# Attention with a feed-forward part on one core: where DVE makes a block's output shift, and which engine normalises the fourth output block

**Profile.** How to read it: one execution, slowest core, us unless ns; L and a number is a source line. 1 busy time by engine, 2 the same in 40 slices (tenths; PEclk the granted TensorE clock), 3 DMA queues, 4 the chain that set the end, 5 groups by cost and what they waited for, 6 DMA issues and landing times.

```text
span 1520.1 us, 49366 instructions
## 1 busy us (share of the span) xinstructions
PE 1504.5 (99%) x21992; PEld 1112.2 (73%) x21992; DVE 1344.9 (88%) x1422; ACT 1194.8 (79%) x2206; POOL 349.5 (23%) x349
## 2 busy tenths in 40 slices
PE   8999999999999999999999999999999999999997
PEld 3344678888888888787677887878877777775475
DVE  5569999999999999999999999999999999998596
ACT  3338888888888888888888888888888888888854
POOL 2600222132211311132213211042212000000176
PEclk9999999999999999999999999999999999999999
DMA  7723111121112110121112111211111212000143
GB/s 237 242 100 131 32 23 24 23 78 23 23 23 78 23 18 10 20 79 23 23 23 78 23 23 23 69 17 18 23 23 23 37 23 37 2 3 2 29 93 101
DMA packets 62260, 72.48 MB, mean 48 GB/s; under 512 B 36512, under 2 KB 46496, under 8 KB 60256
## 3 DMA queue, kind: packets, MB, share of 16 engines
q1 hardware_dynamic: 61504, 68.94, 19.1%
q10 hardware_dynamic: 544, 0.39, 0.1%
HBM read 28.55 MB, written 13.11 MB: 27 GB/s over the span
## 4 chain that ended last, share of the span: by engine, by line
PE 90%; DVE 3%; POOL 3%; SPq 1%; issue 1%; DMA 1%; ACT 0%; POOLq 0%; DVEq 0%; ACTq 0%
PE ring_ps L561 29%; PE score_ps L650 28%; PE pv_ps L594 28%; PE score_ps L538 3%; POOL xz L1054 1%; SPq L467 1%; POOL rstd L988 1%; PE pv_ps L538 1%; POOL k_stack L995 1%; DVE stats L1185 1%; PE score_ps L548 1%; DVE tile_max L1146 0%; DVE rope L1249 0%; DVE rope L1261 0%; DMA w_qk_s<-w_first 0%
## 5 line engine op out<-in xcount | busy, mean ns | idle before, releaser
L1146 DVE TENSOR_REDUCE tile_max<-ring_ps 128x1 f32<-128x1024 f32 x1024 | 1209.2, 1217 | 128.6 <-PE ring_ps L561 123.7
L819 ACT ACTIVATE probs<-score_ps 128x512 f32<-128x512 f32 x2048 | 1110.4, 598 | 204.0 <-PE score_ps L650 145.9
L650 PE MATMUL score_ps<-q_stack,k_stack 99*32 99x512 bf16 x8192 | 886.9, 380 | 0.5 <-ACT probs L819 0.5
L561 PE MATMUL ring_ps<-k_stack,q_stack 96*32 96x512 bf16 x8192 | 740.4, 379 | 0.7 <-DMA q_stack<-rope 0.5
L594 PE MATMUL pv_ps<-probs,v_aug 128*32 128x512 f32 x4096 | 588.0, 592 | 0.0
L650 PEld LDWEIGHTS score_ps<-q_stack,k_stack 99*32 99x32 bf16 x8192 | 421.2, 95 | 144.7 <-issue 81.4
L561 PEld LDWEIGHTS ring_ps<-k_stack,q_stack 96*32 96x32 bf16 x8192 | 406.7, 97 | 159.8 <-issue 107.2
L594 PEld LDWEIGHTS pv_ps<-probs,v_aug 128*32 128x32 f32 x4096 | 223.2, 111 | 13.1 <-ACT probs L819 0.3
L930 POOL TENSOR_TENSOR neg_cuts<-neg_max,zeros 128x16 bf16<-128x16 f32 x31 | 6.8, 220 | 603.6 <-DVE neg_max L1120 603.6
L923 POOL TENSOR_TENSOR v_aug<-v_all,b_v_s 128x256 f32<-128x256 f32 x32 | 23.3, 729 | 236.7 <-PE pv_ps L594 217.0
L943 POOL TENSOR_TENSOR ctx_part<-ctx_turn,recip 128x256 f32<-128x256 f32 x32 | 20.4, 637 | 237.3 <-DVE recip L1174 237.3
(11 more groups left out here) (109 smaller groups left out, 551.8 us busy)
## 6 DMA issues: line engine op xcount, KB each, us to landing
qk_raw<-probs SPq DMA_DIRECT2D x28, 256.0 KB, 3.7
rope<-qk_raw SPq DMA_DIRECT2D x7, 1024.0 KB, 4.8
rope<-qk_raw SPq DMA_DIRECT2D x14, 512.0 KB, 6.8
q_stack<-rope SPq DMA_DIRECT2D x31, 192.0 KB, 3.7
k_stack<-rope SPq DMA_DIRECT2D x31, 192.0 KB, 4.2
xz<-x_tok SPq DMA_DIRECT2D x2, 2048.0 KB, 12.3
q_stack<-rope SPq DMA_DIRECT2D x31, 128.0 KB, 3.7
k_stack<-rope SPq DMA_DIRECT2D x31, 128.0 KB, 3.7
```

The costliest lines, as they stand in the source:

```text
L561: mm = pe.matmul(ring_ps[k % 2][g:g + VCOLS, c * TOK:(c + 1) * TOK], q_stack[0:ROWS, buf, qt * P + g:qt * P + g + VCOLS], k_stack[0:ROWS, ...
L650: mm = pe.matmul(score_ps[n % SCORE_BANKS][g:g + VCOLS, :], k_stack[0:ROWS_M, h % STACKS, kt * P + g:kt * P + g + VCOLS], queries[:, j], s ...
L819: act.activation(probs[:, kt % 2, j, :], score_ps[n % SCORE_BANKS][:, :], ACT.Exp, scale=SCALE).then_inc(exps_done, 1)
L1146: dve.reduce_max(tile_max[:, h % 2, unit // 2, unit % 2:unit % 2 + 1], slot[:, :], AX.X)\
```

**Starting point.**

| | before |
|---|---|
| median of 3 runs | 1521.96 us (1521.3 to 1522.94) |
| profiled execution: its time, its span | 1521.88 us, 1520.1 us |
| PE busy | 1504.5 us, 99% |
| DVE busy | 1344.9 us, 88% |
| ACT busy | 1194.8 us, 79% |
| POOL busy | 349.5 us, 23% |
| mean granted TensorE clock | 0.998 |

**Computes.**

```python
def _layernorm(x, axis=-1, eps=1e-05):
    m = jnp.mean(x, axis=axis, keepdims=True)
    v = jnp.var(x, axis=axis, keepdims=True)
    return (x - m) / jnp.sqrt(v + eps)

x = _layernorm(x + _L0_attn_ref(x, ...), axis=-1)      # attention with rope, 16 heads
x = _layernorm(x + _L0_ffn_ref(x, ...), axis=-1)

# _L0_ffn_ref, with x_prev the tokens moved on by one:
xr = mu_r * x + (1.0 - mu_r) * x_prev
xk = mu_k * x + (1.0 - mu_k) * x_prev
r = sigmoid(einsum('btc,dc->btd', xr, W_r))
k = einsum('btc,dc->btd', xk, W_k)
out = r * einsum('btc,dc->btd', square(relu(k)), W_v)
```

**Change tried.** Block 3 joins the blocks that ACT normalises. In DVE's program the shift of block n-1 now stands between the two halves of `finish` of block n, for n from 4 to 6, ahead of the statistics of block n; the shift of block 6 stands between the first two gate products of block 7. ACT's loop is unchanged in text and now runs `finish_tiles` from block 3 on; POOL's loop normalises three blocks.

```diff
-POOL_OUT = BLOCKS
+POOL_OUT = BLOCKS - 1
...
-            for n in range(POOL_OUT, END):
-                halves(finish, n)
+            for n in range(BLOCKS, END):
+                finish(n, 0)
+                shift_out((n - 1) * TPB, n * TPB, n)
+                finish(n, 1)
                 halves(block_stats, n)
-                shift_out(n * TPB, (n + 1) * TPB, n + 1)
...
             first = END * TPB
             gate_tile(0)
+            shift_out((END - 1) * TPB, END * TPB, END)
             gate_tile(1)
```

**After the run.** Run time stayed within half a per cent, down by 0.2%.

Over 19 runs the changed kernel takes 1519.06 us (1518.36 to 1521.71), the kernel before 1522.13 us (1521.3 to 1522.99): 3.07 us less, a ratio of 0.998 (95% interval 0.9974 to 0.9986).

The account below looks back on a forecast made before the run. DVE, no longer held by POOL, is then bound by TensorE: the fourth gate product moves from 1514.00 to about 1511.0, the chain behind unchanged, 2.97 us off 1521.96; predicted 1519.0 us, range 1518.2 to 1519.9.

Parts of the forecast that it names:

- TensorE runs without a gap and gains nothing; the gain is in the tail behind it: Last 30 us: TensorE runs gapless until its last value product ends at 1510.86, then a serial tail to 1520.1.
- The forecast sum: Tail from the fourth gate product on: 1514.00 becomes 1511.0, the chain behind it unchanged, 2.97 us off 1521.96.
- Until the first gate product of block 7, 3.03 us after its value, DVE waits for POOL: Block 7's start: value there at 1508.27, gated at 1511.30; until then DVE waits for POOL's 1/sqrt of block 6.
- The first gate product of block 7 runs at its value, and the fourth 2.70 us later: Block 7 on DVE: first gate product at about 1508.3, fourth at about 1511.0, just behind its value at 1510.86.
- The shift behind the first gate product finds its input ready: Shift of block 6 on DVE, after block 7's first gate product: no wait, as POOL's inverse is ready near 1508.6.
- POOL's freed 4.83 us are part of what brings this: Block 4's round trip was longer because POOL still normalised block 3 for 4.83 us; the change takes that from POOL.
- The way to slower, near 1523 us: Block 3's shift waits for POOL until about 1493.1; POOL 5 us later would stall TensorE about 4 us; slower 0.03.
- ACT's four more tiles fall into its waits: On ACT, which takes over block 3: its four more tiles fall into its waits; no size given.

**Why the prediction was right, and what it left open.**

The forecast was 1519.0 us, the measured time 1519.06 us. The main cause of the gain is that DVE no longer stands idle in front of the next block's gate products (value times gate) while POOL makes the 1/sqrt for a shift, the bias with which ACT normalises a block: from 1480 us to the end DVE waited 8.6 us for POOL before and 2.3 us after. With the instructions left in their old order and only this wait taken away, by making the shifts with a factor that was ready long before, the kernel took 1519.33 us beside 1522.01 us before. The gain is smaller than the waits that went: DVE was 3.03 us late at block 7's first value, and once it has caught up with TensorE nothing more is to be won.

That forecast and measurement agree to 0.1 us is in part luck. The interval of the ratio, 0.9974 to 0.9986, spans a gain of 2.1 to 4.0 us, and the forecast started from a median of three runs, 1521.96 us, where 19 runs gave 1522.13 us. The steps hold up one by one in the trace, but for two that are marked below:

- *TensorE runs without a gap and gains nothing; the gain is in the tail behind it.* Right: neither trace shows a wait of TensorE from 1480 us on. From TensorE's last value product to the end of the span it was 9.24 us before and 6.23 us after, 3.0 us less, and the medians differ by 3.07 us. The forecast sum was 2.97 us.
- *Until the first gate product of block 7, 3.03 us after its value, DVE waits for POOL.* Too simple: the row of block 6's shift shows a wait of 1.40 us. For the rest DVE was still at block 6, late by the waits of the blocks ahead. The prediction names those waits too, so its sum does not suffer.
- *The first gate product of block 7 runs at its value, and the fourth 2.70 us later.* Right: 0.04 us behind its value, and 2.69 us from the first to the fourth.
- *The shift behind the first gate product finds its input ready.* Right, but narrowly: it shows no wait and takes 0.15 us, and POOL's 1/sqrt had ended 0.14 us before it began (1509.22 and 1509.36 us).
- *POOL's freed 4.83 us are part of what brings this.* The prediction put the two halves of the change, POOL's relief and the moved shifts, into one sentence and did not part them. The runs do. With the shifts moved and block 3 left on POOL the kernel took 1518.8 us (ratio 0.9979, interval 0.997 to 0.9988), the whole gain; with block 3 on ACT and the shifts left in place it took 1521.02 us (0.9996, 0.9987 to 1.0004), no gain that can be told from none. (The second also gives DVE a fourth wait; what the relief would bring without that is not shown.) POOL's work on block 3 did stand on the chain that ended last, but with the shifts moved DVE lost 2.40 us to it and had caught up with TensorE by block 7. A piece of work on the chain is worth what the next chain leaves of it.
- *Moving only the shift nearest to the end* would have been a natural guess, as only that one stands in the tail. Alone it brought 0.5 us of the tail (8.7 us where it was 9.2; at most 0.5 us more was lost as the moved shift took 0.68 us in place of 0.16) and a median of 1521.17 us (ratio 0.9995, interval 0.9987 to 1.0004): its first gate product still came 1.32 us after its value. DVE came late into block 7 by the waits of the blocks ahead. In that trace it waited for no product of TensorE from 1480 us on, so nothing between those waits could take them up.
- *The way to slower, near 1523 us: TensorE held at the value bank that block 4 frees late, because the shift of block 3 waits for POOL.* It did not come in the changed kernel's trace: DVE read the second half from 1494.16 to 1494.85 and TensorE wrote the bank at 1495.88, 1.0 us later. It is real, though: with block 3 on ACT and its shift ahead of both halves, TensorE stood 1.14 us behind DVE at the other value bank. In the changed kernel the first half had been read at 1491.03, ahead of the shift (1494.08) and of TensorE's next write to that bank (1494.16): the split between the halves keeps it clear.
- *ACT's four more tiles fall into its waits.* Right as to the time: they took 2.08 us and began after an idle 1.23 us. They held ACT's next work on block 6's keys until 1496.26, 1.9 us after it could have begun, but TensorE asked for these keys only at 1501.04.

The Trainium skill, Trainium Architecture — The Big Picture, section Inside one NeuronCore, says that each engine has its own instruction stream and that the engines meet only through semaphores. The trace agrees: where the shift stood first in DVE's stream, DVE stood idle for up to 5.78 us, and for the last 4.0 of them the next block's first product lay ready in PSUM.

**What to carry to other kernels.**

When an engine hands something away and needs the answer back, put work that is already ready between the two in its own program, and split that work if an accumulator bank hangs on it. Judge such waits as a row, not one by one: moving the last alone brought 0.5 us of the tail, moving all three brought 3.0 us. They are worth no more than the engine is late at the end. Before work is taken off an engine because the chain of waits names it, ask what waits for it in program order; here moving the waiter made the work harmless.

**What the runs showed of the hardware.**

A shift of four elements per partition, which takes 0.16 us elsewhere, took 0.68 us when only the last shift was moved: it began at 1511.48, while POOL's sum over two tensors in SBUF ran from 1511.41 for 0.72 us, and ended 0.03 us after that sum. In the other direction, in the kernel before, POOL's first tile of block 2 stood beside DVE's mixing of two SBUF tensors and took 2.87 us, the next one 1.22 us:

```profile
1485.33 2.87 POOL L1054 TENSOR_SCALAR xz<-xz,moments,rstd 128x256 f32<-128x256 f32 x1
```

The Trainium skill, GPSIMD Engine Reference, section 1. Specifications, says that POOL shares its SBUF interfaces with VectorE, and that DVE instructions with two SBUF inputs contend with it. Both rows fit that. Another does not show it: with the shifts moved and block 3 left on POOL, DVE's addition of two SBUF tensors took its usual 0.69 us,

```profile
1496.14 0.69 DVE L1264 TENSOR_TENSOR xz<-rope,k_stack 128x512 f32<-128x512 f32 x1
```

although POOL was normalising a tile of block 3 from 1495.45 for its usual 1.22 us. No run here was made to test when the two engines hold each other up, so the cause of the two long instructions is argued and not shown.
